# Two-stage graph layer on 8 cores: the end of the second stage in another order over GpSimd, VectorE and the stores

**Trace summary.** The page is one execution under the profiler, slowest core; times in us unless marked ns, Lnnn a source line. Parts: engine busy times, 40 slices in busy tenths (PEclk is TensorE's granted clock), DMA queues, the critical chain, the costliest instruction groups (busy, mean ns, idle before and its releaser), DMA issues.

```text
span 83.7 us, 1769 instructions; the slowest of 8 cores (82.1 to 83.7 us)
## 1 busy us (share of the span) xinstructions
PE 71.6 (85%) x430; PEld 37.9 (45%) x430; DVE 62.0 (74%) x135; ACT 64.6 (77%) x101; POOL 47.8 (57%) x91
## 2 busy tenths in 40 slices
PE   1999787899999999999999999999999699991000
PEld 0332343454555555555555555555555245680000
DVE  3161969799999999999998979999842186595910
ACT  1523579996979999999998999997971999996400
POOL 3624464344646464659798998798999500328000
PEclk9999999999999999999999999999999999999855
DMA  0989999999999999999999920000000000003250
GB/s 1 263 138 240 247 298 324 336 338 309 343 333 334 336 329 350 323 298 318 357 299 260 205 54 0 0 4 0 0 4 12 8 8 0 0 0 125 100 175 23
DMA packets 6150, 14.84 MB, mean 177 GB/s; under 512 B 756, under 2 KB 2164, under 8 KB 6004
## 3 DMA queue, kind: packets, MB, share of 16 engines
q1 hardware_dynamic: 5844, 14.31, 56.2%
q10 hardware_dynamic: 288, 0.34, 1.2%
HBM read 13.80 MB, written 0.85 MB: 175 GB/s over the span
## 4 chain that ended last, share of the span: by engine, by line
PE 66%; DMA 10%; DVE 7%; issue 5%; SPq 3%; ACT 2%; POOL 2%; DVEq 0%; POOLq 0%; ACTq 0%
PE psum L594 20%; PE psum L590 20%; PE psum L591 19%; DMA x<-x_own 10%; PE psum L629 2%; PE psum L635 2%; PE psum L630 2%; DVE bn L451 2%; POOL rstd L351 1%; DVE h_lo L468 1%; SPq L256 1%; ACT h_own L433 1%; SPq L252 1%; PE psum L652 1%; DVE block_spread L524 1%
## 5 line engine op out<-in xcount | busy, mean ns | idle before, releaser
L590 PE MATMUL psum<-a_hi,h_hi 128*128 128x416 f16 x104 | 35.2, 339 | 0.3 <-ACT h_hi L400 0.2
L591 PE MATMUL psum<-a_lo,h_hi 128*128 128x416 f16 x104 | 35.2, 339 | 0.0
L594 PE MATMUL psum<-a_hi,h_lo 128*128 128x416 f16 x104 | 22.3, 339 | 1.4 <-DVE h_lo L468 1.4
L395 ACT ACTIVATE psum<-x,nmr,rstd 128x512 f32<-128x512 f32 x26 | 20.1, 773 | 1.8 <-POOL nmr L324 1.7
L451 DVE BATCH_NORM_STATS2 bn<-x 128x6 f32<-128x512 f32 x26 | 17.9, 687 | 4.7 <-DMA x<-x_own 4.7
L468 DVE SCALAR_TENSOR_TENSOR h_lo<-psum,h_hi 128x512 f16<-128x512 f32 x26 | 18.0, 692 | 2.1 <-ACT h_hi L406 1.2
L322 POOL TENSOR_TENSOR rstd<-mv,minus_half 128x1 f32<-128x1 f32 x22 | 13.7, 623 | 10.1 <-DVE mv L455 10.1
L324 POOL TENSOR_SCALAR nmr<-mv,rstd 128x1 f32<-128x1 f32 x26 | 12.2, 471 | 4.4 <-POOL rstd L322 3.8
L406 ACT ACTIVATE h_hi<-psum 128x512 f16<-128x512 f32 x22 | 13.1, 597 | 2.0
L594 PEld LDWEIGHTS psum<-a_hi,h_lo 128*128 128x128 f16 x104 | 9.9, 97 | 10.3 <-issue 3.0
L590 PEld LDWEIGHTS psum<-a_hi,h_hi 128*128 128x128 f16 x104 | 10.2, 98 | 9.5 <-issue 1.5
(11 more groups left out here) (68 smaller groups left out, 53.2 us busy)
## 6 DMA issues: line engine op xcount, KB each, us to landing
x<-x_own SPq DMA_DIRECT2D x9, 512.0 KB, 18.9
adjT<-adjT_own SPq DMA_DIRECT2D x11, 416.0 KB, 16.9
x<-x_own SPq DMA_DIRECT2D x7, 256.0 KB, 8.7
w_raw<-w SPq DMA_DIRECT2D x1, 1024.0 KB, 19.5
adjT<-adjT_own SPq DMA_DIRECT2D x3, 208.0 KB, 8.6
out<-rows_out SPq DMA_DIRECT2D x2, 256.0 KB, 2.1
x<-x_own SPq DMA_DIRECT2D x2, 128.0 KB, 3.1
bias<-b SPq DMA_DIRECT2D x1, 256.0 KB, 17.1
```

The lines of the kernel that those rows point to most:

```text
L395: nc.scalar.activation(h32[t % H_RING], x[:, t, :], ACT.Relu, bias=nmr[:, t:t + 1], scale=rstd[:, t:t + 1]).then_inc(h_made, 1)
L590: nc.tensor.matmul(g_acc[c], hi, a_hi[:, t % RING, :], start=(t == 0), stop=False)
L591: nc.tensor.matmul(g_acc[c], hi, a_lo[:, t % RING, :], start=False, stop=False)
L594: return nc.tensor.matmul(g_acc[c], h_lo[:, t % RING, c * P:(c + 1) * P], a_hi[:, t % RING, :], start=False, stop=(t == T - 1))
```

**Starting point.**

| what | value |
|---|---|
| time, median of 3 (lowest, highest) | 84.69 us (84.61, 85.22) |
| profiled execution: its own time, span of its slowest core (3) | 85.14 us, 83.7 us |
| spans of the eight cores | 82.1 to 83.7 us |
| busy: TensorE, VectorE, ScalarE, GpSimd | 85%, 74%, 77%, 57% of the span |
| VectorE's sum of block 1's rows (line 530) | at 77.36 us for 0.69 us, after 0.82 us of waiting for ScalarE |
| VectorE's statistics of block 2's second half (line 567) | at 75.77 us for 0.43 us |
| last count of ScalarE (line 373) | read out at 75.62 us for 0.21 us |
| VectorE's flag (line 585) | at 79.73 us for 0.13 us |

**Reference program.**

```python
h = jnp.maximum(_layernorm(x, axis=-1), 0.0)
x = x + (jnp.matmul(adj, jnp.matmul(h, weight)) + bias)
h = jnp.maximum(_layernorm(x, axis=-1), 0.0)
x = x + _L1_gnn_ref(h, adj, rel_pair_index, Wq, bq, Wk, bk)
# _L1_gnn_ref: scores of node pairs, masked wherever adj is not exactly 1.0
mask = (1.0 - aggregator_matrix).astype(bool)
scores = jnp.where(mask[None], -jnp.inf, scores)
scores = scores.at[:, di, di].set(1e-07)
attn = jax.nn.softmax(scores, axis=2)
```

**Patch.** GpSimd takes block 2's power ahead of that of the last 32 rows, and also makes those rows' normalized and summed values, which VectorE made before. VectorE sums the counts right behind block 2's statistics, ahead of their aggregation; it writes the flag before the sums of blocks 1 and 2, and makes block 2's bias before block 1's sum. SyncE issues the first half of block 2 ahead of the last 32 rows. The general path waits for the new semaphore of the last rows.

```diff
@@ def sync_stores(sp):
             store_block(sp, 1, slice(0, D), 1)
+            store_block(sp, 2, HALF_COLS[0], 1)
             first, rows = BLOCKS[LAST]
             sp.wait_ge(rows_made[LAST], 1)
             sp.dma_start(dram["out"][first:first + rows, :].rearrange("r (q j) -> q r j", q=PARTS), rows_last[:]
                          ).then_inc(stored[LAST], 16)
-            store_block(sp, 2, HALF_COLS[0], 1)
@@ def pool_rows(pool):
             block_bias(1)
+            block_scale(2)
+            pool.wait_ge(block_var[LAST], 1)
+            nc.gpsimd.tensor_scalar(above_last[:], x1_last[:], mv[:, T + LAST, 0:1], 0.0, ALU.subtract, ALU.max
+                                    ).then_inc(above_made, 1)
             block_scale(LAST)
-            block_scale(2)
+            of = slice(T + LAST, T + LAST + 1)
+            pool.wait_ge(above_made, 1)
+            pool.wait_ge(block_rstd[LAST], 1)
+            nc.gpsimd.tensor_scalar(h2_last[:], above_last[:], rstd[:, of], 1.0, ALU.mult, ALU.mult
+                                    ).then_inc(h2_last_made, 1)
+            pool.wait_ge(h2_last_made, 1)
+            nc.gpsimd.tensor_tensor(rows_last[:], h2_last[:], x1_last[:], ALU.add).then_inc(rows_made[LAST], 1)
@@ def dve_rows(dve):
-            linked(nc.vector.bn_stats(block_spread[:, 2, 6:12], products[2][1][1]))
+            nc.vector.bn_stats(block_spread[:, 2, 6:12], products[2][1][1]).then_inc(last_spread, 1)
+            dve.wait_ge(act_counted, len(CHUNKS))
+            nc.vector.tensor_reduce(ones_of_row[:], ones_seen[:], AX.X, ALU.add).then_inc(ones_summed, 1)
+            dve.wait_ge(last_spread, 1)
             block_variance(2)
-            add_rows(1)
             dve.wait_ge(block_rstd[2], 1)
             nc.vector.tensor_scalar(nmr[:, T + 2:T + 3], mv[:, T + 2, 0:1], rstd[:, T + 2:T + 3], -1.0, ALU.mult,
                                     ALU.mult).then_inc(block_nmr[2], 1)
-            s = T + LAST
-            dve.wait_ge(block_rstd[LAST], 1)
-            linked(nc.vector.tensor_scalar(h2_last[:], x1_last[:], mv[:, s, 0:1], rstd[:, s:s + 1], ALU.subtract,
-                                           ALU.mult))
-            nc.vector.scalar_tensor_tensor(out=rows_last[:], in0=h2_last[:], scalar=0.0, in1=x1_last[:],
-                                           op0=ALU.max, op1=ALU.add).then_inc(rows_made[LAST], 1)
-            dve.wait_ge(act_counted, len(CHUNKS))
-            nc.vector.tensor_reduce(ones_of_row[:], ones_seen[:], AX.X, ALU.add).then_inc(ones_summed, 1)
+            dve.wait_ge(ones_total, 1)
+            nc.vector.tensor_scalar(flag[0:1, 0:1], flag_acc, float(P * T * R), None, ALU.add).then_inc(flag_made, 1)
+            add_rows(1)
             add_rows(2, 0)
             add_rows(2, 1)
-            dve.wait_ge(ones_total, 1)
-            nc.vector.tensor_scalar(flag[0:1, 0:1], flag_acc, float(P * T * R), None, ALU.add).then_inc(flag_made, 1)
```

More of the change, by code:

```diff
@@ L95, in gnn_kernel @@
         flag_made = ctx.enter_context(nc.semaphore("flag_made"))
+        h2_last_made = ctx.enter_context(nc.semaphore("h2_last_made"))
         unpacked = ctx.enter_context(nc.semaphore("unpacked"))
@@ L98, in gnn_kernel @@
         engines = (nc.sync, nc.gpsimd, nc.scalar, nc.vector, nc.tensor)
-        finish_rows = own_rows(nc, dram, own, psum, stored, flag_made, ctx)
+        finish_rows = own_rows(nc, dram, own, psum, stored, flag_made, h2_last_made, ctx)
         for engine in engines:
@@ L106, in gnn_kernel @@
                     engine.wait_ge(stored[b], STORE_COUNTS[b])
+            for engine in engines:
+                engine.wait_ge(h2_last_made, 1)
             for cols, product in own["products"][-1]:
@@ L136, in gnn_kernel, with own_rows @@
             nc.sync.wait_ge(stored[b], STORE_COUNTS[b])
-def own_rows(nc, dram, own, psum, stored, flag_made, ctx):
+def own_rows(nc, dram, own, psum, stored, flag_made, h2_last_made, ctx):
     with ExitStack() as buffers:
@@ L164, in own_rows @@
         rows_last = sb("rows_last", [P, PART_COLS], F32)
+        above_last = sb("above_last", [P, PART_COLS], F32)
         spread_last = sb("spread_last", [P, 6], F32)
@@ L240, in own_rows @@
         link = sem("dve_link")
+        last_spread = sem("last_spread")
         block_var = [sem(f"block_var{b}") for b in range(len(BLOCKS))]
@@ L245, in own_rows @@
         rows_made = [sem(f"rows_made{b}") for b in range(len(BLOCKS))]
+        above_made = sem("above_made")
         act_counted = sem("act_counted")
```

**Estimate beforehand.** The prediction took TensorE's jump to bound the kernel, with block 2's last store 0.7 us behind: 0.7 us from the jump plus 0.45 us from the stores, less 0.25 us of collisions, gains 0.9 us, giving 83.8 us (83.2 to 84.5).

**Effect.** Change in run time: -1.1%.

The changed kernel takes 84.05 us (83.88 to 84.52, 6 runs) against 85.07 us for the kernel before beside it: a ratio of 0.989, with a 95% interval of 0.984 to 0.994. It is about 1% faster.

The account below looks back on a forecast made before the run.

Parts of the forecast that it names:

- The jump binds first, and leaves the critical path: At the end, TensorE's jump behind the flag's matmul closes the span; started 2.5 us sooner, TensorE is through near 81.2 us.
- The worth of the jump, 0.7 us: At the end, block 2's last store binds 0.7 us behind TensorE's jump, so freeing the jump gains 0.7 us.
- The stores, 0.45 us gained less 0.25 us for collisions: Block 2's last store, issued by ScalarE 0.4 to 0.5 us sooner, near 79.45 us, gains 0.45 us, less 0.25 us of collisions.
- the 0.25 us for collisions: Block 1's store, issued 0.4 us later, meets block 2's, giving back an estimated 0.1 to 0.3 us.
- level with ScalarE's: GpSimd makes the last rows near 79.4 us against 78.8; their store is issued about 79.6 us, level with ScalarE's store.
- GpSimd's durations: For the last rows, GpSimd takes a power, two operations of about 0.3 us and an addition of 0.45 us, with handovers.

**Why the prediction was right, and where its steps missed.**

**The main cause.** The kernel became 1.1% faster because its end no longer waits for TensorE's jump to the second stage's end. The jump now starts 2.6 us sooner, measured from the start of VectorE's statistics of block 2's second half (0.8 us behind it on every core, 3.5 us before). In the kernel before, the jump began at 79.2 us behind the flag's matmul, took 3667 ns, and TensorE's branch at 83.6 us closed the span of 83.7 us. After the change it began at 76.1 us and TensorE was through at 80.7 us. That the jump was the cost is shown by moving it alone: with only the flag's matmul put behind the jump the kernel took 82.89 us, a ratio of 0.978, though the counts were summed as late as before.

How the 1.0 us splits up is known less well. With only the counts summed sooner the kernel took 84.56 us against 84.86, a ratio of 0.995: the median core's span fell by 0.7 us on average, but the longest didn't, since 30 of 72 cores took over 82.5 us, and in the profile two of eight cores waited for a late part of a store. With only block 2's power and bias put first it took 85.12 us (ratio 1.006). With both, and the flag written ahead of the sums, it took 84.14 us (0.9905), which is as fast as the whole change. So about 0.4 us came with the early sum alone and another 0.4 us with the new order on top of it, which costs time as long as the jump ends the kernel; why it makes late parts rarer (11 of 72 cores over 82.5 us) is open. Moving the last 32 rows to GpSimd added nothing (84.05 us, ratio 0.989, with it).

**The total.** 83.8 us was forecast, within 83.2 to 84.5; 84.05 was measured. The gain of 0.9 us was about that of the measurement (85.07 less 84.05 is 1.0), and that is in part luck. The forecast took both terms, 0.7 us from the jump and 0.2 us net from the stores, from the spans. Of the measured gain about 0.4 us lies outside them: the time exceeded the longest span by 1.42 us in the kernel before and by 1.05 us in the changed one. The longest span fell by only 0.5 us, from 83.5 to 83.05 us.

**The jump binds first, and leaves the critical path.** This was right. The forecast had TensorE through near 81.2 us on the profiled core's clock, 5.4 us behind the statistics of block 2's second half, and it was through 5.4 us behind them (80.66 less 75.25 us). The Trainium skill, in Runtime: NRT & Kernel Launch, section Instruction fetch mechanics, says that a taken branch out of the instructions held "forces a DMA fetch of the target page before execution can continue", in blocks of 16 KiB. The trace agrees in kind: one fetch of 16384 bytes runs from 80.35 to 81.44 us inside TensorE's jump on core 3 before, and the same jump costs the other engines 33 to 53 ns. The jump ended at 82.90 us, 1.5 us behind the end of that fetch, and no run here takes that part apart.

**The worth of the jump, 0.7 us.** Mis-sized: it was taken as the distance from TensorE's end (83.7 us) to the last store's wait (83.0 us), as if that store did not depend on the jump. With the jump taken ahead of the flag's matmul, and no store issued sooner, the kernel gained 2.0 us. The store itself was held back: before, all but two parts of block 2's two stores had landed by 82.17 us on core 3, and the last two came at 82.67 and 82.97 us, with a fetch of the jump running from 80.35 to 81.44 us. With the jump moved to 73 us the last five parts came within 0.15 us of each other (core 4), and the last landed 2.3 us after the later issue instead of 3.1.

**The stores, 0.45 us gained less 0.25 us for collisions.** This step failed. ScalarE's store was issued 0.6 us sooner (3.50 us behind the statistics against 4.12) and landed within 1.9 us, but it no longer set the end. Block 1's store was issued 0.2 us later (2.56 us behind them against 2.36) and not 0.4; what the 0.25 us for collisions stood for was not measured by itself. The prediction had the last rows' store "level with ScalarE's" and gave it no landing time of its own. It was issued at 79.36 us, 0.6 us behind ScalarE's, and landed at 82.8 us, 3.4 us later. That this store set the end is shown by leaving out GpSimd's addition of 0.45 us in front of it: the time fell to 82.84 us, a ratio of 0.973. Putting the last rows back on VectorE, with their store ahead of block 2's first half, made the median core's span 0.6 us shorter, both with the jump behind the flag's matmul (81.62 against 82.18 us) and with it ahead (81.63 against 82.25 us). The time followed only in the second case (83.56 us, ratio 0.983, against 84.13 us, ratio 0.990).

**GpSimd's durations.** Two operations of about 0.3 us were forecast; they took 0.72 and 0.37 us, the power between them 0.77 us instead of 0.53, and the addition 0.45 as forecast. The Trainium skill, in SBUF — State Buffer, section SBUF: two separate sides, says that VectorE with two operands in SBUF and GpSimd reading SBUF take turns at one pair of ports, and the other waits. The power agrees in kind: it took 0.77 us where it began while VectorE's sum of block 1 still had 0.34 us to run (77.38 us, the sum from 77.03 to 77.72), and 0.55 us where VectorE was idle. A wait of the whole 0.34 us would have made it 0.89. The 0.72 us of the first operation began before the sum and no run here takes it apart.

**What stays open.** Why the last rows' store has a part 0.7 us behind the others even with TensorE's fetches over by 79 us (82.28 and 83.00 us on core 3) was not settled. An instruction fetch of 8192 bytes on another queue ran nearby, at 81.37 us, but no kernel took it away alone. Nor do the traces say which DMA engine a part went through, so that a fetch and a late part were on the same one is inferred from their going away together. Where the 0.4 us outside the spans come from isn't in the traces either; they go with a span that ends on TensorE's branch.

**What to carry to other kernels.**

Look at the sequencers' jumps and loads at the end of a kernel, not only at busy rows and waits: here a jump of 3.7 us stood nowhere in the profile's chain of waits, and putting one matmul behind it was worth twice as much as the whole reordering. Take a jump while the engine is idle anyway, and well ahead of the last stores. When a change makes another store the last one, price its landing from its own issue. Judge an 8-core kernel by its latest core as well as by the median core, and by the spans of all executions and not of the profiled one alone: here the profile of one kernel showed 1.4 us won on the median core, the average over nine executions was 0.7 us, and late parts of stores hid it all on the longest core. Test a part of a change on top of the part that clears the end as well as alone: the new order of block 2 cost 0.3 us alone and paid 0.4 us behind the early sum. And an operation that another engine waits for, as the flag's matmul here, is held by a jump put ahead of it.

**What the runs showed of the hardware that was not expected.**

On all eight cores before, SyncE's last wait ended within 0.15 us of the start of TensorE's load of the flag, which follows the jump (81.9 and 81.9, 82.6 and 82.5, 82.1 and 82.1, 83.0 and 83.1 us on the first four): the late part of the store and the end of the jump came together. The same held with block 2's power put first alone (82.7 and 82.7 us on core 0).

A late part can be very late: with the counts summed sooner alone, core 7 waited until 83.58 us for the last of a store whose other parts had landed by 81.24 us, and its span was 1.1 us longer than the next, which had a late part as well (82.55 us, the others by 81.17). With the jump put ahead as well, the longest of the eight cores took 6.56 us from the start of those statistics to its end, and the median 6.48.

The time of a kernel exceeded the longest span of its cores by 1.36 to 1.46 us in all 54 executions that were averaged of the two kernels that end on TensorE's branch, and by 1.01 to 1.10 us in all 47 of the eight that end on SyncE's wait for a store.
